# Reordering the fill of a fused feed-forward, state-space and feed-forward kernel on eight cores

## The edit

Row tiles 3 and on are loaded once the first half of the state matmuls of tile 2 is put out, GpSimd no longer waits for row tile 0, and the diagonals of D and the exponent of the decays are put out one by one after the first weight matmul of pass 0. In the named tiles the second norm half and its copy out of PSUM go to VectorE. A PSUM bank given back comes free one unit later. The sum over experts is made in two halves that GpSimd adds, one buffer of squares is left instead of two, a fifth buffer holds products, and the state sums follow three units behind instead of two. Priorities of the fill, and the place of the projections, change too.

```diff
-    ww = [A(f"ww{i}", [P, 1024], BF16) for i in range(4)]
+    ww = [A(f"ww{i}", [P, 1024], BF16) for i in range(5)]
-    sq = [A(f"sq{i}", [P, 512], F32) for i in range(2)]
+    sq = [A(f"sq{i}", [P, 512], F32) for i in range(1)]
-        [(acols, d_alog), (selb, d_selb), (bdt, d_bdt), (dcols, d_dp), (mcol, d_mask)])]
+        [(selb, d_selb), (acols, d_alog), (bdt, d_bdt), (dcols, d_dp), (mcol, d_mask)])]
...
     def load_piece():
...
+        if q == NPC:
+            load_proj()
...
-    E.wait("gpsimd", x_tok[0])
...
-    t = E.op("scalar", lambda e: e.activation(acols[:], acols[:], AF.Exp), t_al)
-    tk["acols"] = E.op("gpsimd", lambda e: e.tensor_scalar_mul(acols[:], acols[:], -1.0), t)
-    for k in range(KT):
-        tk["dgd"] = E.op("gpsimd", lambda e, k=k: e.tensor_scalar_mul(
+    def decays():
+        t = E.op("scalar", lambda e: e.activation(acols[:], acols[:], AF.Exp), t_al)
+        tk["acols"] = E.op("gpsimd", lambda e: e.tensor_scalar_mul(acols[:], acols[:], -1.0), t)
+
+    def diag_d(k):
+        tk["dgd"] = E.op("gpsimd", lambda e: e.tensor_scalar_mul(
             dgd[:, k * P:(k + 1) * P], identb[:], dcols[:, k:k + 1]), tk["dcols"], tk["identb"])
...
     def give(b, tok):
         bank_tok[b] = tok
-        bank_free.append(b)
+        defer(1, lambda: bank_free.append(b))
...
+    def by_vector(kind, i, half):
+
+        return half == 1 and ((kind, i) in (("a", 0), ("a", 1), ("a", 2), ("b", 0), ("c", 7), ("c", 8)))
...
+        if by_vector(kind, i, half):
+            L[kind, i, half] = tk["xn", i] = tk["nrm", s] = E.op("vector", lambda e: e.tensor_scalar(
+                xlm[:, o], xs[i % 8][:, o], mv[s][:, 0:1], mv[s][:, 1:2], ALU.subtract, ALU.mult),
+                L["r", kind, i], L[kind, i, 0], xlm_free[half])
+            return
...
+        if by_vector(kind, i, half):
+            t = E.op("vector", lambda e: e.tensor_copy(dst, src), L["tr", kind, i, half], *after)
+        else:
+            t = E.op("scalar", lambda e: e.activation(dst, src, AF.Copy), L["tr", kind, i, half], *after)
...
-        def mix(i):
+        def mix(i, half):
             _, V, _, j = home(p, i)
-            t = E.op("vector", lambda e: e.tensor_reduce(
-                vv[j][:], V.rearrange("p (a r) -> p r a", r=NST), AX.X, ALU.add), S["m", i], vec_free.get(j))
+            S["vv", i, half] = E.op("vector", lambda e: e.tensor_reduce(
+                vv[j][:, half * NST:(half + 1) * NST],
+                V[:, half * 512:(half + 1) * 512].rearrange("p (a r) -> p r a", r=NST), AX.X, ALU.add),
+                S["m", i], vec_free.get(j))
+
+        def outer(i):
+            _, V, _, j = home(p, i)
+            t = E.op("gpsimd", lambda e: e.tensor_tensor(
+                vv[j][:, 0:NST], vv[j][:, 0:NST], vv[j][:, NST:2 * NST], ALU.add), S["vv", i, 0], S["vv", i, 1])
...
-            main.append(step(lambda: u_mm(i, jc, q2), pe=1.1 + 0.27 * (q2 == 0), need=[(("U", p, i), 0)],
+            main.append(step(lambda: u_mm(i, jc, q2), pe=1.1 + 0.27 * (q2 == 0), need=[(("U", p, i), 1)],
...
-                    out.append(step(lambda i=i: load_x(i), need=[(("w", 0, 0, 1, 3), 0)], name=("ld", i)))
+                    out.append(step(lambda i=i: load_x(i), need=[(("a", 0, 2, 0, 3), 0)], name=("ld", i)))
...
-        steps.append(step(proj_a, pe=1.8 * len(tiles), need=[(("x", "b", i, 1), 1) for i in tiles]))
+        steps.append(step(proj_a, pe=1.8 * len(tiles), need=[(("x", "b", i, 1), 1) for i in tiles],
+                          name=("pa", c)))
         for j in range(len(tiles)):
-            steps.append(step(lambda j=j: proj_b(j), pe=1.0))
+            steps.append(step(lambda j=j: proj_b(j), pe=0.6, need=[(("pa", c), 1 + j)]))
         if c > 0:
-            steps.append(step(proj_c, pe=1.8 * len(tiles)))
+            steps.append(step(proj_c, pe=1.8 * len(tiles), need=[(("pa", c), 3)]))
...
-                ww[u % 4][:], hh[u % 3][:], crep[:, g * 1024:(g + 1) * 1024], ALU.mult),
-                scan_tok[u], cr_tok[c, g], yw_tok.get(u - 4))
+                ww[u % 5][:], hh[u % 3][:], crep[:, g * 1024:(g + 1) * 1024], ALU.mult),
+                scan_tok[u], cr_tok[c, g], yw_tok.get(u - 5))
...
-        if g == (2 if per == 4 else 0):
+        if g == (1 if per == 4 else 0):
             prep_dx(K + 2)
...
-        emit_y(u - 2)
+        emit_y(u - 3)
...
-    fill = [outs, route, first, norms0, main0, norms1]
+    fill = [first, outs, route, norms0, main0, norms1]
+    todo = [decays] + [lambda k=k: diag_d(k) for k in range(KT)]
     while ("done", 0) not in done_at:
         advance()
-        if ("w", 0, 0, 2, 3) in done_at and "wxa" not in tk:
-            load_proj()
         pump(fill, 3.5, 9.0)
+        if ("w", 0, 0, 0, 0) in done_at and todo:
+            todo.pop(0)()
```

More of the change, by code:

```diff
@@ L139, in build_nc @@
     rt = [A(f"rt{i}", [P, NEXP], F32) for i in range(3)]
-    vv = [A(f"vv{i}", [P, NST], F32) for i in range(3)]
+    vv = [A(f"vv{i}", [P, 2 * NST], F32) for i in range(3)]
     st = {kj: A(f"st{kj}", [P, 24], F32) for kj in ("a0", "a1", "a2", "b0", "b1", "b2", "c0", "c1")}
@@ L176, in load_x @@
                          tk.get(("xn", i - 8)))
-    for i in (0, 1, 2):
-        load_x(i)
+    load_x(0)
+    load_x(1)
+    load_x(2)
     k1 = [E.dma("sync", f"k{i + 1}", dst[:], src.ap()) for i, (dst, src) in enumerate(
-        [(acols, d_alog), (selb, d_selb), (bdt, d_bdt), (dcols, d_dp), (mcol, d_mask)])]
-    t_al, tk["selb"], tk["bdt"], tk["dcols"], tk["mcol"] = k1
+        [(selb, d_selb), (acols, d_alog), (bdt, d_bdt), (dcols, d_dp), (mcol, d_mask)])]
+    tk["selb"], t_al, tk["bdt"], tk["dcols"], tk["mcol"] = k1
     tick = [0]
@@ L238, in write_back, with load_proj @@
                                        ring_tok[q])
+    def load_proj():
+        tk["wxa"] = E.dma("gpsimd", "k8", wxa[:], d_wxa.ap())
+        tk["wxb"] = E.dma("gpsimd", "k9", wxb[:], d_wxb.ap())
+        tk["wdt"] = E.dma("gpsimd", "k10", wdt[:], d_wdt.ap())
     def load_piece():
@@ L303, in ln_fin @@
         t = E.op("scalar", lambda e: e.activation(mv[s][:, 1:2], mv[s][:, 1:2], AF.Exp, scale=cst[:, 2:3]), t)
+        L["r", kind, i] = t
         L[kind, i] = E.op("gpsimd", lambda e: e.tensor_scalar(
             nb[s][:], mv[s][:, 0:1], mv[s][:, 1:2], -1.0, ALU.mult, ALU.mult), t)
+    def by_vector(kind, i, half):
+        return half == 1 and ((kind, i) in (("a", 0), ("a", 1), ("a", 2), ("b", 0), ("c", 7), ("c", 8)))
     def ln_norm(kind, i, half):
@@ L330, in ln_out @@
         o = bank(b).bitcast(BF16)
-        t = E.op("scalar", lambda e: e.activation(
-            dst, o[:, 0:1024].rearrange("p (k t) -> p k t", k=8), AF.Copy), L["tr", kind, i, half], *after)
+        src = o[:, 0:1024].rearrange("p (k t) -> p k t", k=8)
+        if by_vector(kind, i, half):
+            t = E.op("vector", lambda e: e.tensor_copy(dst, src), L["tr", kind, i, half], *after)
+        else:
+            t = E.op("scalar", lambda e: e.activation(dst, src, AF.Copy), L["tr", kind, i, half], *after)
         give(b, t)
@@ L405, in a_out @@
             b, t = S["ab", i, h], S["a", i, h]
-            t1 = E.op("scalar", lambda e: e.activation(sq[h][:], bank(b), AF.Square), t, sq_free[h])
+            t1 = E.op("scalar", lambda e: e.activation(sq[0][:], bank(b), AF.Square), t, sq_free[0])
             t2 = E.op("scalar", lambda e: e.activation(V[:, h * 512:(h + 1) * 512], bank(b), AF.Copy),
@@ L414, in a_sum @@
             j = home(p, i)[3]
-            S["r", i, h] = sq_free[h] = E.op("vector", lambda e: e.tensor_reduce(
-                arr[j][:, h * 32:(h + 1) * 32], sq[h][:].rearrange("p (a r) -> p a r", r=NST), AX.X, ALU.add),
+            S["r", i, h] = sq_free[0] = E.op("vector", lambda e: e.tensor_reduce(
+                arr[j][:, h * 32:(h + 1) * 32], sq[0][:].rearrange("p (a r) -> p a r", r=NST), AX.X, ALU.add),
                 S["sq", i, h], rt_free.get(j))
@@ L434, in mix @@
                 rt[j][:].unsqueeze(2).broadcast_to((P, NEXP, NST)),
-                vv[j][:].unsqueeze(1).broadcast_to((P, NEXP, NST)), ALU.mult), t)
+                vv[j][:, 0:NST].unsqueeze(1).broadcast_to((P, NEXP, NST)), ALU.mult), t)
         def u_tr(i):
@@ L532, in ffn @@
             route.append(step(lambda i=i: pick(i), dve=0.2, need=[(("as", p, i, 1), 0)], name=("pk", p, i)))
-            route.append(step(lambda i=i: mix(i), dve=2.0, need=[(("pk", p, i), 2)], name=("mix", p, i)))
+            route.append(step(lambda i=i: mix(i, 0), dve=1.0, need=[(("pk", p, i), 2)], name=("mx", p, i)))
+            route.append(step(lambda i=i: mix(i, 1), dve=1.0, need=[(("mx", p, i), 1)], name=("mix", p, i)))
+            route.append(step(lambda i=i: outer(i), need=[(("mix", p, i), 0)]))
             route.append(step(lambda i=i: u_tr(i), pe=0.8, bank=True, need=[(("mix", p, i), 2)]))
@@ L785, in emit_y @@
                 t = E.op("tensor", lambda e, q=q, j=j: e.matmul(
-                    at(j), ww[u % 4][:, q * 256 + j * P:q * 256 + (j + 1) * P], identb[:],
```

(15 more changed lines are left out.)

## What the kernel has to compute

```python
def ffn(x, A, B, W, bias):                       # 64 experts of rank 16, the best 4 of them
    vecs = einsum('arh,bsh->bsar', A, x)
    arrows = norm(vecs, axis=-1)
    routes = one_hot(top_k(arrows, 4)).sum(-2) / 4
    v = einsum('bsa,bsar->bsr', routes, vecs)
    return einsum('bsh,jh->bsj', x, W) + bias + einsum('bsa,ajr,bsr->bsj', routes, B, v)

def ssm(x):                                      # 16 states for each of 2048 channels
    delta_r, Bm, Cm = split(x @ W_xproj.T)       # 128, 16, 16
    delta = softplus(delta_r @ W_dt.T + b_dt)
    h_t = exp(delta * -exp(A_log)) * h_(t-1) + delta * Bm * x
    return sum(h * Cm) + x * D_param

x = x + 0.5 * ffn(layernorm(x))
x = x + ssm(layernorm(x))
x = x + 0.5 * ffn(layernorm(x))
```

## Baseline

| | before |
|---|---|
| median of three runs | 1289.15 us |
| the profiled execution's own time | 1284.22 us |
| its span (slowest core, 3) | 1282.6 us |
| spans of the eight cores | 1271.9 to 1282.6 us |
| busy: PE / DVE / ACT / POOL | 930.1 / 828.2 / 783.1 / 788.6 us |
| PE busy, 0 to 40 us / 40 to 80 / 80 to 120 / 120 to 160 / 160 to 200 | 0 / 27.77 / 29.33 / 40.00 / 9.47 us |
| DVE busy, 500 to 800 us (300 us) | 252.03 us |
| POOL busy, 500 to 800 us (300 us) | 258.71 us |
| PE busy, 1180 to 1210 us / 1210 to 1240 / 1240 to 1283 | 18.50 / 23.97 / 33.25 us |

### One profiled run, no edit

One profiled execution on the slowest core, in us unless ns is written; L12 is line 12 of the kernel. 1 busy time (PEld: TensorE's weight loads), 2 busy tenths in 40 slices (PEclk: granted clock), 3 DMA queues, 4 the chain that ended last, 5 costly groups with the idle time before them and its releaser, 6 DMA issues.

```text
span 1282.6 us, 22195 instructions; the slowest of 8 cores (1271.9 to 1282.6 us)
## 1 busy us (share of the span) xinstructions
PE 930.1 (73%) x7086; PEld 556.9 (43%) x7086; DVE 828.2 (65%) x625; ACT 783.1 (61%) x1846; POOL 788.6 (61%) x826
## 2 busy tenths in 40 slices
PE   0487923455677678886688996589979697995777
PEld 0143411222344455554555553456656464653333
DVE  1112313558865568996589997479999598998110
ACT  0420026889954868767786785787778687775400
POOL 2243202104685558996589889668999779888010
PEclk9997966668988779998799999789999899998798
DMA  9388994317899404553044554117646555570375
GB/s 195 77 127 134 166 209 125 97 51 174 173 207 223 128 9 128 164 152 110 1 133 139 158 168 122 48 52 217 186 143 163 140 184 137 157 229 3 106 183 171
DMA packets 51250, 175.99 MB, mean 137 GB/s; under 512 B 6268, under 2 KB 6720, under 8 KB 49984
## 3 DMA queue, kind: packets, MB, share of 16 engines
q1 hardware_dynamic: 41456, 139.82, 36.7%
q0 software_dynamic: 9680, 34.74, 17.5%
HBM read 184.08 MB, written 25.20 MB: 163 GB/s over the span
## 4 chain that ended last, share of the span: by engine, by line
PE 37%; ACT 20%; issue 13%; POOL 11%; DMA 10%; DVE 8%; SPq 0%; ACTq 0%; DVEq 0%; POOLq 0%
ACT da L744 11%; PE ps L464 10%; PE ps L395 6%; DVE hh L757 6%; POOL ww L761 6%; PE ps L484 5%; PE ps L720 5%; PE ps L785 4%; DMA ring<-wts 4%; ACT xlm L311 3%; DMA ring<-wbf 2%; DMA dcolsS<-D_cols 2%; POOL diagb L815 2%; ACT xlt L331 1%; PE ps L322 1%
## 5 line engine op out<-in xcount | busy, mean ns | idle before, releaser
L757 DVE TENSOR_TENSOR_SCAN hh<-da,ps 128x1024 bf16<-128x1024 bf16 x288 | 645.4, 2271 | 132.5 <-PE ps L727 52.4
L761 POOL TENSOR_TENSOR ww<-hh,crep 128x1024 bf16<-128x1024 bf16 x256 | 543.3, 2126 | 113.2 <-DVE hh L757 102.1
L744 ACT ACTIVATE da<-dl,acols 128x255 bf16<-128x255 f32 (+1 forms) x1280 | 508.5, 474 | 114.1 <-DVE hh L757 113.8
L464 PE MATMUL ps<-ring,xlt 128*128 128x512 bf16 x1024 | 259.7, 394 | 10.5 <-DMA ring<-wts 5.5
L720 PE MATMUL ps<-diagb,dxt 128*128 128x256 bf16 (+1 forms) x1088 | 192.5, 292 | 29.2 <-DVE hh L757 28.1
L785 PE MATMUL ps<-identbS,ww 128*128 128x128 bf16 x2048 | 165.0, 226 | 33.7 <-POOL hlast L765 24.7
L484 PE MATMUL ps<-ring,ut 128*128 128x512 bf16 x512 | 135.7, 395 | 28.7 <-ACT ut L451 13.1
L464 PEld LDWEIGHTS ps<-ring,xlt 128*128 128x128 bf16 x1024 | 98.7, 101 | 116.5 <-issue 28.4
L785 PEld LDWEIGHTS ps<-identbS,ww 128*128 128x128 bf16 x2048 | 130.7, 101 | 41.4 <-issue 38.3
L322 PE MATMUL ps<-identbS,xlm 128*128 128x128 bf16 x416 | 42.2, 263 | 146.1 <-ACT xlm L311 100.0
L395 PE MATMUL ps<-ring,xlt 128*128 128x512 bf16 x512 | 135.2, 409 | 7.8 <-ACT xlt L331 6.3
(11 more groups left out here) (85 smaller groups left out, 869.7 us busy)
## 6 DMA issues: line engine op xcount, KB each, us to landing
ring<-wbf SPq DMA_DIRECT2D x192, 512.0 KB, 5.7
ring<-wts POOLq DMA_DIRECT2D x64, 512.0 KB, 12.4
wbf<-ring SPq DMA_DIRECT2D x32, 512.0 KB, 9.4
x<-x_tm SPq DMA_DIRECT2D x9, 1024.0 KB, 8.7
out_tm<-x SPq DMA_DIRECT2D x32, 256.0 KB, 5.5
crep<-crow SPq DMA_DIRECT2D x16, 256.0 KB, 5.1
wxa<-WxTa POOLq DMA_DIRECT2D x1, 512.0 KB, 15.7
wdt<-WdT POOLq DMA_DIRECT2D x1, 512.0 KB, 18.5
```

What stands on the lines that cost most here:

```text
L464: t = E.op("tensor", lambda e, q=q, k=k: e.matmul(bank(b), X[:, k * P:(k + 1) * P], piece(n)[:, q * 512:(q + 1) * 512], start=(k == 0), st ...
L744: t = E.op("scalar", lambda e, q=q, n=n: e.activation(da[u % 3][:, q * T + 1:(q + 1) * T], dl[K % 3][:, 1:T], AF.Exp, scale=acols[:, k * N ...
L757: scan_tok[u] = E.op("vector", lambda e: e.tensor_tensor_scan(hh[u % 3][:], da[u % 3][:], ps[:, s * 1024:(s + 1) * 1024], 0.0, ALU.mult, A ...
L761: w_tok[u] = E.op("gpsimd", lambda e: e.tensor_tensor(ww[u % 4][:], hh[u % 3][:], crep[:, g * 1024:(g + 1) * 1024], ALU.mult), scan_tok[u] ...
```

## On the chip

Run time went down by 6.0%.

The kernel with the change takes 1211.57 us (median of four runs, 1209.99 to 1216.32) beside 1288.41 us for the kernel before: a ratio of 0.9401, with a 95% interval of 0.9349 to 0.9452. The forecast of 1252 us, with 1230 as its lower bound, was too high by 40 us.

A forecast was written before the change was run, and what follows sets the result against it. The prediction took the fill, until about 212 us, and the loop of 288 scan units as what matters. It summed 1289 - 25 (fill start) - 10 (fill end) - 2 (loop) = 1252 us, range 1230 to 1277.

The forecast's parts named there:

- the start of the fill: Before the first scan: TensorE would start 15 to 20 us earlier, closing nearly all of a DMA hole; 25 us won.
- the loop of scans: 288 scan units after the fill: later state sums remove most of a 22.0 us wait, later banks cost; net 2 us.
- banks handed on later cost side work; net 2 us: In the scan loop: PSUM banks freed a unit later would cost side work, leaving 2 us of the state sums' gain.
- The state sums three units behind: In the scan loop: state sums a unit later would remove most of TensorE's 22.0 us wait on GpSimd.
- The end of the fill, counted as 10 us of 43: Before the first scan: waits of 25.82 and 17.41 us; loading rows earlier would win 10 us of the 43.
- The doubt that weighed against it: At the fill's end: tile 0's second layer norm must still follow the last residual, limiting the gain to 10 us.
- The other doubt: When scans start: pieces of the next pass would be less far ahead, also limiting the gain to 10 us.
- The DMA hole: In the fill: DMA engines nearly idle from about 48 to 75 us, some 27 us; about 25 us should close.
- VectorE's norm halves, counted as nothing: Second norm halves moved to VectorE: they run after the ScalarE half, so would win about nothing.

## Review

### Why the prediction was wrong

The kernel went from 1288.41 to 1211.57 us, a ratio of 0.9401. The sum behind the forecast of 1252 us counted 25 us for the start of the fill, 10 us for its end and 2 us for the loop of scans; measured, the first scan comes 44.7 us earlier and the loop from first to last scan is 26.1 us shorter. Two things carry most of it. Handing PSUM banks on a unit later is the largest: undone alone it lets the time rise from 1211.57 to 1241.19 us, and made alone in the kernel before it takes 2.5% off (ratio 0.9750). Loading rows early is the second: undone alone it lets the time rise to 1235.58 us. The earlier start of TensorE is the third: undone alone it moves the first scan by 14.2 us and the time to 1220.87 us. The two parts of the fill make up its gain, 30.4 us for the rows and 14.2 us for the start.

**The step that failed: "banks handed on later cost side work; net 2 us".** The banks' term had the wrong sign: later banks were the gain of the loop, not a cost. The loop went from 960.9 to 934.8 us; with the banks handed on at once again in the changed kernel it is 962.4 us, and with later banks alone in the kernel before it is 927.7 us. What was overlooked is that a bank counted as free when the copy or the residual that empties it was put out, not when it had run. The next matmuls that took it were put out straight behind, and TensorE, which works through its queue in order, stood still until ScalarE had come to that copy through its own queue. With banks handed on at once, a second half of transposes waited 3.29 us for a copy that stood behind four decays, and VectorE stood idle for 5.22 us before the scan behind them. A unit later that copy has mostly run: from the second chunk of scans on, the transposes' waits on copies fall from 31.7 to 16.6 us and VectorE's idle time ahead of scans from 90.4 to 60.7 us by this line alone. VectorE's busy time in the loop stays at 770 us, and its idle time falls from 190 to 158 us, which is the gain. No side work was left over by it: the part after the last scan is 100.8 us before and 99.1 us with that line.

That this line carries the loop is shown both ways round. That the transposes are the whole of it is not: their waits over the whole loop fell by 21 us (39.7 to 18.4, means of the cores) and the loop by 33 us; matmuls behind each such wait are late as well, and TensorE's granted clock rose from 0.905 to 0.923, which was not told apart. The clock can't be the whole either, since with all of the change it is 0.897 and the loop is 26 us shorter than before. The rest of the change costs the loop some 7 us beside this line alone; with the row loads put back it is 928.1 us, and with the late start put back 929.5 us.

The Trainium skill, in PSUM — Partial Sum Buffer, section "Engine vs sequencer instructions", says that ScalarE's queue is strictly first in, first out, and that matmuls start in program order; the trace agrees, with the 3.29 us above. The Trainium skill's Perfetto Trace Analysis, section "Matmuls", advises that independent matmul groups rotate through different banks, so that emptying one overlaps the next group; the trace agrees, with the 31.7 us that the transposes waited where they took the bank just left.

**The state sums three units behind.** The prediction expected them to remove most of TensorE's 22.0 us wait for GpSimd, and they did (3.3 us). As a gain this was a wait moved, not time won: with the sums two units behind again the wait returns (25.1 us) and the time is 1210.81 us, the same; the input matmuls' wait for the scans falls from 37.2 to 23.5 us instead. Alone in the kernel before they take the ratio to 0.9933. What the later sums spare VectorE ahead of adding them it loses ahead of the scans: in the changed kernel 25 us (51.4 to 26.4) against 27 us (86.9 to 113.6, means of the cores), which is nothing, and in the kernel before 29 us (47.8 to 18.5) against 16 us (131.7 to 147.5), which is a little.

**The end of the fill, counted as 10 us of 43.** The mechanism was right and the size far too small: put back alone, the row loads are worth 30.4 us at the first scan and 24 us of the time. Row tile 4 left the queue of write-backs, and the stretch from the last residual to the first scan fell from 49.6 to 16.2 us; with the row loads alone put back it is 49.6 us again. The scan does not need that row; the norm of row 4 stood ahead of it in program order, while the scan's own projections were done at 177.8 us, 31 us before its first step size. The doubt that weighed against it, that the second norm of tile 0 must follow the last residual anyway, was real but cheap: that norm, its projections and the first decays together are the 16.2 us that are left. The other doubt, that pieces of the next pass would be less far ahead when the scans begin, cost no more than some microseconds: with the row loads put back the loop was 6.7 us shorter, and the first chunk of scans accounts for 5 us of it (127.4 against 132.6 us).

**The start of the fill, counted as 25 us.** Too large. The DMA hole, which by its row lay at about 43 to 71 us and not at 48 to 75, went from some 27 to 6 us, but a later one grew from some 5 to 12 us, so about 14 us of idle DMA were won. Nor did the DMA bound the end of the pass: in the kernel before TensorE was busy for 40.00 of the 40 us from 120 to 160 us, which the table ahead of the prediction shows. Put back alone, the late start moves the first scan by 14.2 us. TensorE gained 26.3 us at its first instruction and 18.9 us at the end of tile 0's first half, because it then waited for pieces, and 14.8 us at the last residual. In the change as a whole the last residual came only 10.1 us earlier (11.7 us as a mean of the cores); what took the rest, perhaps the norms of rows 3 and 4 that now run among the routing of pass 0, was not tested alone, but with the row loads put back it came earlier still (151.57 against 155.23 us).

**VectorE's norm halves, counted as nothing.** The part after the last scan went from 100.8 to 99.2 us, and it is 99.1 and 99.2 us in the kernel before with later banks alone and with later sums alone, which have no VectorE halves; so no gain of theirs shows. In the fill they were not tried alone.

### What to carry to other kernels

Where a program gives out instructions ahead of time to engines that work in order, a buffer should be handed on when its reader will have run, not when the reader has been put out; a pool that is free too early can turn into waits at the head of a queue that others depend on. A load that nothing holds back belongs ahead of every transfer in its queue that waits for something; here that won 30 us of the fill and cost 7 us of the loop. And a wait that is removed is worth its time only if the engine doesn't wait for the next thing instead: ask which engine paces the stretch before counting it.

### What the runs showed that was not expected

A wait of 25 us on TensorE cost nothing, and transposes' waits that differed by 21 us went with 33 us of the loop. TensorE's waits did not price these changes; VectorE's idle time between first and last scan did (190 to 158 us for the banks, 164 against 162 us for the sums). In chunks 1 to 3 (each about 215 us) the slowest core's granted clock was 0.87, 0.92 and 0.90 after, against 0.89, 0.94 and 0.93 before, so with the whole change the loop became shorter at a clock that was no higher. The fill's late start was absorbed step by step, from 26.3 us at TensorE's first instruction to 14.8 us at the end of the pass.
